# Two-round GRU graph kernel: one load of the sorted list with its neighbours, a reordered prologue, and a row stream with another start and end

### What does this kernel compute?

```python
h = x
deg = segment_sum(ones(25000), dst)
for t in range(2):
    m = concat([h[src], h[dst]]) @ W_msg[t].T + b_msg[t]
    agg = segment_sum(m, dst)
    gi = agg @ W_ih[t].T + b_ih[t]            # r, z, n parts of 128 each
    gh = h @ W_hh[t].T + b_hh[t]
    r, z = sigmoid(ir + hr), sigmoid(iz + hz)
    n = tanh(inn + r * hn)
    h = where(deg > 0, (1 - z) * n + z * h, h)
out = layernorm(x + h)                        # eps 1e-5, over the 128 features
```

### What was edited?

- `dst` is loaded once into rows of 130 entries (each with the entry before and the entry after), in place of three loads of rows of 128 with offsets 0, 1 and -1: ten list transfers in place of 13. The first indices are loaded for one block (`FIRST = 1`, before 2) and on ScalarE's queue.
- The mask is computed first of all and stored and loaded by itself (`same_out`, `same_load`); the counts follow (`deg_out`, `degl_load`). Weight turning on TensorE comes before the lists' turning; biases come as rows and are turned by TensorE; the second round's weights are loaded later; the bias rows `WB` are made after the first scans, and TensorE waits for them just before it uses them.
- Row stream: sub-blocks 0 and 1 get their statistics in the prologue (`EARLY = 2`), ahead of VectorE's work on the lists, and four sub-blocks are loaded before the mask. The other 96 are spread over 52 steps (`NB + MORE`), so the last statistics and rows fall into the first steps of round 2. The tail of `ln_apply` after round 1 is gone.
- The table rows have two buffers (`rows0`, `rows1`), and the last two table stores no longer stand behind later stores of the stream on the SyncE queue.

```diff
-FIRST = 2
+EARLY = 2
+MORE = 3
+FIRST = 1
...
+    STAT_STEP = [-1] * EARLY + [s * (NB + MORE) // (SUBS - EARLY) for s in range(SUBS - EARLY)]
+    APPLY_STEP = [STAT_STEP[min(SUBS - 1, s // QUAD * QUAD + QUAD - 1)] + 1 + s % QUAD // 2 for s in range(SUBS)]
+    STATS = [[(s, j) for s in range(SUBS) if STAT_STEP[s] == g for j in range(SUB // 2)] for g in range(2 * NB)]
+    APPLIES = [[(s, r) for s in range(SUBS) if APPLY_STEP[s] == g for r in range(SUB)] for g in range(2 * NB)]
...
-        rows = sb("rows", [P, SLOTS])
+        rows = [sb(f"rows{k}", [P, SLOTS]) for k in range(2)]
...
         def _(sp):
...
-            sp.wait_ge(pads_set, 1)
-            for k, a, o in ((0, dst, 0), (1, dst, 1), (2, src, 0), (3, dst, -1)):
-                if o < 0:
-                    part_row(k, a, 0, P + o, 0, -o)
-                    whole_rows(k, a, P + o, 1, P)
-                else:
-                    whole_rows(k, a, o, 0, P)
-                whole_rows(k, a, P * P + o, P, FULL)
-                part_row(k, a, FULL * P + o, REM - o, FULL, 0)
+            def dst_windows(t0, t1):
+                c = t0 // P
+                sp.dma_start(raw_dst[t0 - c * P:t1 - c * P, c, :],
+                             bass.AP(dst.tensor, t0 * P - 1, [[P, t1 - t0], [1, P + 2]])).then_inc(lists_in, 16)
+            edge = P + (FULL - P) // 16 * 16
+            dst_windows(1, P - 15)
+            dst_windows(P - 15, P)
+            dst_windows(P, edge)
+            src_list(0, P)
+            src_list(P, edge)
+            sp.wait_ge(pads_set, 1)
+            in_row(raw_dst[0:1, 0, 1:P + 2], dst[0:P + 1])
+            dst_windows(edge, FULL)
+            in_row(raw_dst[FULL - P:FULL - P + 1, 1, 0:REM + 1], dst[FULL * P - 1:E])
+            src_list(edge, FULL)
+            in_row(raw_src[FULL - P:FULL - P + 1, P:P + REM], src[FULL * P:E])
...
+            def stream(g):
+                loads = [s for s in range(SUBS) if STAT_STEP[s] == g + 1]
+                stores = [s for s in range(SUBS) if APPLY_STEP[s] == g]
+                for n in range(max(len(loads), len(stores))):
+                    for s in loads[n:n + 1]:
+                        ln_load(s)
+                    for s in stores[n:n + 1]:
+                        ln_store(s)
...
+            for s in range(SUBS):
+                if STAT_STEP[s] <= 0:
+                    ln_load(s)
+            sp.wait_ge(same_ready, 1)
+            list_store(same_out, rows_d[0], b_same)
+            sp.wait_ge(same_out, 2 * 16)
+            same_load(0)
+            same_load(1)
             sp.wait_ge(deg_ready, 1)
-            for k, t in enumerate((b_same, b_hi, b_lo)):
...
-            sp.wait_ge(deg_out, 6 * 16)
-            row_load(0)
-            row_load(1)
+            list_store(deg_out, rows_d[1], b_hi)
+            list_store(deg_out, rows_d[2], b_lo)
+            sp.wait_ge(deg_out, 4 * 16)
+            degl_load(0)
+            degl_load(1)
             spill(0)
-            for s in range(2):
-                ln_load(s)
...
-            for b in range(NB + 2):
+            for b in range(NB):
                 if 2 <= b:
                     rows_store(b - 2)
-                if b + 2 < NB + 2:
-                    row_load(b + 2)
+                row_load(b + 2)
                 if b + 1 < NB:
                     spill(b + 1)
...
-                if 2 * b + 2 < SUBS:
-                    ln_load(2 * b + 2)
-                if b >= 2:
-                    ln_store(2 * b - 4)
-                if 2 * b + 3 < SUBS:
-                    ln_load(2 * b + 3)
-                if b >= 2:
-                    ln_store(2 * b - 3)
...
+                stream(b)
+            rows_store(NB - 2)
+            rows_store(NB - 1)
...
             for b in range(NB):
...
                 if u is not None and u + 2 < UNITS:
                     src_load(u + 2)
+                stream(NB + b)
...
         def _(pe):
...
+            pe.wait_ge(w_in[0], 6 * 16)
+            turn_ih(0, 0, psS)
+            turn_ih(0, 1, psD)
+            turn_hh(0, psR)
+            nc.tensor.transpose(psH[:, 0:16], brow[0:16, :], ident[0:16, 0:16]).then_inc(b_turned, 1)
             pe.wait_ge(idx_f, 1)
...
                 pe.wait_ge(degl_in[d], (g // 3 + 1) * 32)
+                if b == 0:
+                    pe.wait_ge(w_ready, t + 1)
...
         def _(act):
...
             def evac_rows(b):
                 act.wait_ge(back_done, b + 1)
-                if b >= 1:
-                    act.wait_ge(rows_out, b * 16)
-                nc.scalar.activation(rows[:, :], psH[:, :], ACT.Copy).then_inc(rows_ready, 1)
+                if b >= 2:
+                    act.wait_ge(rows_out[b % 2], b // 2 * 16)
+                nc.scalar.activation(rows[b % 2][:, :], psH[:, :], ACT.Copy).then_inc(rows_ready, 1)
...
-                ln_apply(2 * b - 4, 0, 4)
+                ln_apply(b, 0, 4)
                 sigmoid_r(b)
                 search(b)
-                ln_apply(2 * b - 4, 4, 8)
-                ln_apply(2 * b - 3, 0, 2)
+                ln_apply(b, 4, 10)
                 tanh(b)
-                ln_apply(2 * b - 3, 2, 6)
+                ln_apply(b, 10, 14)
                 sigmoid_z(b)
                 if b >= 1:
                     evac_rows(b - 1)
-                ln_apply(2 * b - 3, 6, 8)
+                ln_apply(b, 14, None)
             evac_rows(LAST)
-            for s in range(2 * NB - 4, SUBS):
-                ln_apply(s, 0, SUB)
...
         def _(dve):
...
-            dve.wait_ge(lists_in, 13 * 16)
...
+            piece_stats([(s, j) for s in range(EARLY) for j in range(SUB // 2)])
+            dve.wait_ge(lists_in, LISTS * 16)
...
+            nc.vector.tensor_tensor(b_same2, f_dst2, near[:, :, 0:P], ALU.is_equal).then_inc(same_ready, 1)
```

More of the change, by code:

```diff
@@ L43, in build @@
     QUADS = SUBS // QUAD
+    LISTS = 10
+    assert FULL - P > 16 and (FULL - P) % 16 and C1 // 32 * 32 <= (FULL - P) // 16 * 16
     assert SUBS - QUADS * QUAD == 2
@@ L122, in over_h1 @@
             return a if dt is F32 else a.bitcast(dt)
-        raw_idx = [over_h1(2 * P, I32) for _ in range(4)]
-        f_idx = [over_h1(2 * P) for _ in range(4)]
+        raw_src = over_h1(2 * P, I32)
+        raw_dst = over_h1(2 * (P + 2), I32).rearrange("p (c f) -> p c f", c=2)
+        f_src, f_dst = (over_h1(2 * P) for _ in range(2))
+        near = over_h1(2 * (P + 2)).rearrange("p (c f) -> p c f", c=2)
         f_same = over_h1(2 * P)
         f_out = over_h1(2 * P)
-        f_node, f_prev, f_head, f_local, f_deg = (over_h1(2 * P) for _ in range(5))
+        f_node, f_head, f_local, f_deg = (over_h1(2 * P) for _ in range(4))
         ones_f = over_h1(2 * P)
@@ L134, in build @@
         wmsg_sb = [over_h1(2 * 2 * P).rearrange("p (c f) -> p c f", c=2) for _ in range(2)]
+        brow = over_h1(P)
+        bcol = over_h1(16)
         wih_sb = [over_h1(3 * 2 * P).rearrange("p (g f) -> p g f", g=3) for _ in range(2)]
@@ L167, in build @@
         carry_in = sem("carry_in")
+        same_ready = sem("same_ready")
+        same_out = sem("same_out")
         deg_ready = sem("deg_ready")
+        b_turned = sem("b_turned")
         deg_out = sem("deg_out")
@@ L211, in build @@
         rows_ready = sem("rows_ready")
-        rows_out = sem("rows_out")
+        rows_out = sems("rows_out", 2)
         ln_in = sems("ln_in", LN_RING)
@@ L261, in _ @@
         def _(sp):
[L262 to L270, removed]
@@ L287, in row_load, with src_list @@
-            def row_load(g):
-                b, k, d = g % NB, g % 2, g % 3
+            def src_list(t0, t1):
+                c = t0 // P
+                sp.dma_start(raw_src[t0 - c * P:t1 - c * P, c * P:(c + 1) * P],
+                             src[t0 * P:t1 * P].rearrange("(t p) -> t p", p=P)).then_inc(lists_in, 16)
+            def dst_windows(t0, t1):
+                c = t0 // P
+                sp.dma_start(raw_dst[t0 - c * P:t1 - c * P, c, :],
+                             bass.AP(dst.tensor, t0 * P - 1, [[P, t1 - t0], [1, P + 2]])).then_inc(lists_in, 16)
@@ new lines, in in_row @@
+            def in_row(to, a):
+                sp.dma_start(to, a.rearrange("(a n) -> a n", a=1)).then_inc(lists_in, 16)
+            edge = P + (FULL - P) // 16 * 16
[4 more added lines that the diff above has]
+            src_list(P, edge)
+            sp.wait_ge(pads_set, 1)
+            in_row(raw_dst[0:1, 0, 1:P + 2], dst[0:P + 1])
+            dst_windows(edge, FULL)
+            in_row(raw_dst[FULL - P:FULL - P + 1, 1, 0:REM + 1], dst[FULL * P - 1:E])
@@ L289, in row_load, with same_load @@
+            src_list(edge, FULL)
+            in_row(raw_src[FULL - P:FULL - P + 1, P:P + REM], src[FULL * P:E])
+            def same_load(g):
+                b, k = g % NB, g % 2
                 if g >= 2:
@@ L293, in row_load, with degl_load @@
                 sp.dma_start(same[k][:, :], rows_d[0:1, cols(b)].broadcast_to([P, SLOTS])).then_inc(same_in[k], 16)
+            def degl_load(g):
```

(208 more changed lines are left out.)

25 lines of the change are left out of this document (5 added, 20 removed).

### What did one profiled run look like?

How to read it: one execution, slowest core, us unless ns; L and a number is a source line. 1 busy time by engine, 2 the same in 40 slices (tenths; PEclk the granted TensorE clock), 3 DMA queues, 4 the chain that set the end, 5 groups by cost and what they waited for, 6 DMA issues and landing times.

```text
span 1156.1 us, 15486 instructions
## 1 busy us (share of the span) xinstructions
PE 1038.9 (90%) x3894; PEld 507.4 (44%) x3894; DVE 893.1 (77%) x2176; ACT 764.3 (66%) x1904; POOL 787.2 (68%) x791
## 2 busy tenths in 40 slices
PE   1699899999999999999953999999999999999990
PEld 1344444445444445444421445444445444454430
DVE  2689998888898898888871687777777778777872
ACT  0168679999898999999874455555555555554341
POOL 5767667776766777667005647777777777777775
PEclk9899999989999999999985999999999999999995
DMA  4579899999999999999955444444444444443310
GB/s 110 140 276 328 271 291 344 343 310 336 322 326 327 344 317 348 338 321 329 315 195 164 113 119 134 131 135 131 125 137 128 136 137 127 125 131 110 114 58 33
DMA packets 121671, 246.29 MB, mean 213 GB/s; under 512 B 27887, under 2 KB 52691, under 8 KB 121582
## 3 DMA queue, kind: packets, MB, share of 16 engines
q1 hardware_dynamic: 92206, 193.72, 48.9%
q0 software_dynamic: 25088, 49.87, 15.8%
q10 hardware_dynamic: 4288, 1.71, 0.6%
HBM read 143.84 MB, written 102.93 MB: 213 GB/s over the span
## 4 chain that ended last, share of the span: by engine, by line
PE 44%; DVE 21%; ACT 18%; issue 7%; DMA 6%; SPq 2%; POOL 1%; DVEq 0%; ACTq 0%; POOLq 0%
ACT lnbuf L720 10%; DVE st L983 5%; PE psN L558 4%; PE psR L543 4%; PE psR L545 4%; PE psZ L563 4%; PE psI L560 4%; PE psZ L562 4%; PE psZ L561 4%; PE psI L559 4%; PE psR L547 4%; DMA h_rows<-rows 3%; PE psV L590 2%; DVE aT L906 2%; DVE dhT L915 2%
## 5 line engine op out<-in xcount | busy, mean ns | idle before, releaser
L720 ACT ACTIVATE lnbuf<-lnbuf,small 128x128 f32<-128x128 f32 (+1 forms) x784 | 321.2, 487 | 5.1 <-DVE small L972 4.2
L407 POOL DMA_INDIRECT srcbuf<-h_rows,pos x196 | 195.7, 998 | 126.2 <-issue 121.9
L407 POOL DMA_INDIRECT srcbuf<-in_x,idx x188 | 191.0, 1016 | 95.2 <-issue 54.3
L439 POOL DMA_INDIRECT out_rows<-h,idx x196 | 202.1, 1031 | 73.5 <-issue 58.6
L407 POOL DMA_INDIRECT dstbuf<-in_x,idx x188 | 181.6, 966 | 57.3 <-issue 56.7
L704 ACT ACTIVATE rn<-rn,bias 128x512 f32<-128x512 f32 x98 | 70.8, 722 | 151.4 <-DVE rn L935 151.3
L983 DVE BATCH_NORM_STATS2 st<-lnbuf 128x6 f32<-128x256 f32 x392 | 148.1, 419 | 3.7 <-DMA lnbuf<-in_x 3.7
L692 ACT ACTIVATE rn<-psR,bias 128x512 f32<-128x512 f32 x98 | 66.6, 680 | 106.4 <-PE psR L549 106.4
L906 DVE TENSOR_TENSOR_SCAN aT<-same,aT,psS 128x512 f32<-128x512 bf16 x96 | 122.2, 1273 | 3.2 <-PE psS L519 3.2
L949 DVE TENSOR_TENSOR dd<-zz,dd 128x512 f32<-128x512 f32 x98 | 67.8, 692 | 70.6 <-ACT zz L699 70.5
L559 PE MATMUL psI<-aT,WA 128*128 128x512 f32 x196 | 103.6, 611 | 0.0
(11 more groups left out here) (191 smaller groups left out, 1864.0 us busy)
## 6 DMA issues: line engine op xcount, KB each, us to landing
lnbuf<-in_x SPq DMA_DIRECT2D x97, 512.0 KB, 7.2
out_rows<-lnbuf SPq DMA_DIRECT2D x97, 512.0 KB, 6.6
same<-rows_d SPq DMA_DIRECT2D x98, 128.0 KB
h_rows<-srcbuf SPq DMA_DIRECT2D x49, 256.0 KB, 4.6
xd_spill<-dstbuf SPq DMA_DIRECT2D x49, 256.0 KB, 5.1
h_rows<-rows SPq DMA_DIRECT2D x49, 256.0 KB
deg_rep<-deg_d SPq DMA_DIRECT2D x49, 256.0 KB, 3.3
dstbuf<-xd_spill SPq DMA_DIRECT2D x49, 256.0 KB, 2.8
```

The source lines that it names most:

```text
L407: nc.gpsimd.indirect_dma_start(out=buf[:, tcol(t)], out_offset=None, in_=rows_of, in_offset=bass.IndirectOffsetOnAxis(ap=index(t), axis=0) ...
L439: nc.gpsimd.indirect_dma_start(out=out, out_offset=bass.IndirectOffsetOnAxis(ap=idx[:, 2, c:c + 1], axis=0), in_=h1[:, tcol(c)], in_offset ...
L720: last = nc.scalar.activation(lnbuf[s % LN_RING][0:n, r, :], lnbuf[s % LN_RING][0:n, r, :], ACT.Identity, bias=small[v][0:n, 4, c:c + 1], ...
```

### How fast was the old version?

| | before |
|---|---|
| median of 3 runs | 1157.96 us (1156.53 to 1158.42) |
| the profiled execution's own time | 1157.93 us |
| its span | 1156.1 us |
| TensorE busy | 1038.9 us (90%) |
| VectorE busy | 893.1 us (77%) |
| ScalarE busy | 764.3 us (66%) |
| GpSimd busy | 787.2 us (68%) |
| DMA bytes, mean rate | 246.29 MB, 213 GB/s |

### What did the forecast say?

Round 1 was taken as nearly filled by ScalarE (93% busy), TensorE (97%) and DMA (96%). Prologue, round 1, change of rounds and round 2 summed as 1158 - 14 - 16 - 6 + 5 = 1127 us, range 1110 to 1143.

### Faster or slower?

New time over old: 0.9939, so faster.

The changed kernel takes 1150.92 us (median of 4 runs, 1149.8 to 1152.72) against 1158.19 us before (4 runs): a ratio of 0.9939, 95% interval 0.9922 to 0.9955. The forecast was 1127 us, 1110 to 1143. The way was right, the size was not.

What follows compares the result with a forecast made beforehand.

Steps and rivals of the forecast that it cites:

- Prologue, 14 us forecast: Prologue: VectorE starts on lists at about 18 us, step 1's loads issue 12 us earlier; step 1 about 14 us earlier.
- Round 1, 16 us forecast: Round 1: 1.2 of 16 ACTIVATE (0.46 us) leave each step; 0.33 us off each of 47 steps, 16 us.
- DMA, busy 96% of round 1: Round 1: DMA listed busy 96% beside ScalarE and TensorE; an eighth of a megabyte saved each step.
- Change of rounds, 6 us forecast: Change of rounds: last table store no longer issued behind 16 ACTIVATE of the stream, saving 6 us.
- Round 2, 5 us back forecast: Round 2: four steps get some 15 ACTIVATE and seven statistics more, about 1.2 us each, 5 us lost.
- The way to end slower: Early statistics delay indices and masks 8 us, gathers pace round 1, round 2 costs more: 1165 us; chance of slower 0.04.

### Why was the prediction right in its direction and wrong in its size?

The main cause of the small gain is the new plan of the row stream over 52 steps with eight buffers. With the stream put back to two sub-blocks a step, and all else of the change kept, the kernel took 1130.75 us in place of 1150.92. The rest of the change is worth 27.8 us (1158.57 - 1130.75); the stream's plan gives 20.2 of them back: 10.4 us behind the change of rounds, 6.5 in round 1, and the rest mostly between the two. Against the forecast the kernel is 24 us too slow; about 20 of them lie in round 1 (16 us less forecast, 4.2 more measured) and 5 in round 2. A step is counted here from the first gate's sigmoid on ScalarE to the same one of the next block.

- **Prologue, 14 us forecast: right in size, in part by luck.** The forecast had VectorE start on the lists at 18 us, and the stream's loads for step 1, for which VectorE had waited, issued 12 us earlier. Step 1 began at 48.0 us in place of 62.1, 14.1 us earlier. But VectorE began on the lists at 14.0 us, and those loads were issued at 37.4 us in place of 56.7, 19 us earlier, so that nothing waited for them any more. Step 1 then waited for its gathers, whose rows TensorE could begin to turn at 44.4 us; the forecast didn't count that wait. What each part of the prologue brought wasn't tried apart.
- **Round 1, 16 us forecast: the step that failed, in two ways.** The forecast took 0.33 us off each of 47 steps because each would have 1.2 ACTIVATE (0.46 us of ScalarE) fewer. The changed kernel took 4.2 us more for them. First, a wait was overlooked: with the stream slowed but still eight buffers deep, 12 loads stand in the same step as the store of the buffer they reuse. That store takes up to 8.4 us to land, SyncE stands, and VectorE stands behind it. With a ninth buffer steps 1 to 48 took 519.4 us in place of 532.6: 13.2 us. Second, the gain itself was too large. Without those waits the spread brought 6.8 us against two sub-blocks a step under the same prologue (526.1 to 519.4), 0.14 us a step; 4.4 of them lie behind step 7, which both kernels reach at 117 us. The mean falls, but the plan deals in whole sub-blocks: most steps still have two, and such steps keep their length to 0.1 us (steps 14 to 18: 11.0, 12.5, 10.9, 11.1, 11.1 us before; 11.0, 12.5, 10.9, 11.2, 11.1 after). A step with one sub-block of statistics fell at best from 10.2 to 8.3 us (step 19), and the step behind it, with no rows to apply, was not shorter (11.2 before, 12.0 after). What holds that step wasn't tried apart.
- **DMA, busy 96% of round 1, stood in the forecast beside ScalarE's 93% and TensorE's 97%, and bytes saved were counted with the work saved. It sets no full step.** With an eighth of the stream's stores the DMA share fell to 0.77 and full steps kept their length. The Trainium skill, page "Perfetto Trace Analysis", section "Identifying the Most-Contended Engine", says that occupancy of the 16 DMA engines misleads as a measure of how contended they are. The runs here agree: 0.92 busy against 0.77, and the same steps.
- **Change of rounds, 6 us forecast: right in size, in part by luck.** 42.0 us became 35.4. The forecast counted the 6 us for which the last table store had stood behind rows of the stream. It left out that the last table rows had waited 6.4 us for the only row buffer, which the second buffer takes away as well. From the start of step 48 to the landing of the last table store it is 14.0 us in place of 23.7, 9.7 less; from there to step 49 it is 3.1 us more (21.4 in place of 18.4), which the forecast didn't count either. With the stream put back the whole took 32.4 us, with nine buffers 31.5. As the kernel with nine buffers has the same stream work left over, that work alone is not what cost the 3.1 us. With eight buffers the last load of round 1 was issued at 587.8 us, 0.9 us ahead of the last table stores, with nine 4.9 us ahead of them; that this is the cause wasn't tried.
- **Round 2, 5 us back forecast: mis-sized, it was 10.4.** Steps 49 to 55 took 71.4 us against 61.0. The forecast spread the left-over work over four steps at 15 ACTIVATE each. In truth step 52 gets 32, and 22 of them, 8.55 us, stand between tanh and the sigmoid that the next update needs: 17.2 us for a step of 10.2. With the last two sub-blocks moved to the next step it took 12.6 us, but the kernel 1150.24 us, as GpSimd's scatters, which wait for the stream's last store, then set the pace of round 2.
- **The way to end slower** that was named (statistics ahead of the lists hold up the indices by 8 us, and the gathers then pace round 1) did not come: indices were there 9.2 us earlier (first gather by them at 19.3 us in place of 28.5). Gathers do pace the first steps, up to 60 us, but from that earlier start.

### What carries over to other kernels?

When a stream is slowed against the loop that carries it, check the distance in steps between the store of a buffer and the load that reuses it, for the worst place of the new plan and not for its mean: here 12 of 90 loads lost one step of distance and cost more than the lighter steps gave. Work saved in the mean shortens only the steps that lose a whole piece, and work put elsewhere must be counted at the fullest step and by what it stands ahead of in that engine's order. Before a delay is moved to a later step, look for who waits for its last store: here GpSimd, which needs 10.3 us for each step of round 2 and so had no slack to win it back.

### What did the runs show of the hardware that was not expected?

A 512 KB store of the stream took 5.4 to 8.4 us to land around step 24 of round 1, with a median of 6.8 us from 200 to 540 us (DMA share 0.92). With an eighth of its bytes it still took 5.3 us (share 0.77). A 256 KB table store took 3.28 us at the change of rounds (share 0.60), and one of the same size 7.28 us in round 1 of the kernel before. GpSimd's eight indirect transfers a step take 10.3 us back to back, as much as a whole step of round 2 (10.2 us): it is busy only 68% of the span, yet when it began its scatters 2.8 us later, with the other engines 7.3 us ahead of where they had been, it still set the pace some 40 steps later.
